# Splitting the last three tables' lookups into two column halves in a recommendation tower

### What does this kernel compute?

```python
e = jnp.stack([tbl_0[ids[:, 0]], ..., tbl_26[ids[:, 26]]], axis=1)      # (512, 27, 128)
z = all dot products e[b, i] . e[b, j] with i < j                         # (512, 351)
h = jnp.concatenate([z, dense_ctx], axis=1)                               # (512, 367)
h = jnp.maximum(h @ W_top1 + b_top1, 0.0)                                 # (512, 512)
h = jnp.maximum(h @ W_top2 + b_top2, 0.0)                                 # (512, 256)
y = h @ W_top3                                                            # (512, 1)
```

### Which lines change?

Tables 9, 10 and 11 make one-hots and products for the samples 0 to 255 (chunks 0 and 1) in the table stage; three further runs, numbered 12 to 14, make those for the samples 256 to 511. The one-hots of these runs (`late`, letter `o`) stand ahead of the first fill, their products (`v`) between the chunks' steps. Only the fills of chunks 2 and 3 wait for them. The step `pack` is cut in two, `flips` (`p`) and `rings` (`r`), and one gathered group and the second layers get other places in the order.

```diff
 ORDER = (
-    "wwgwwgwwgwwgwwwwgwwgwwgwwgwwgwwwwg"
-    "ffffpggffffTp1gffff2Tp1gg2gTffffp1T212"
+    "wwgwwgwwgwwgwwwwgwwgwwgwwwwgwwowwoog"
+    "ffffpvvgrffffpTgvv1rgvv2Tffffp1rggg2gTffffp1r2T12"
 )
...
+    LATE = 3
+    RUNS = WHOLE + LATE
...
+    def source(k):
+
+        return k if k < WHOLE else k - LATE
+
+    def columns(k):
+
+        return (0, B) if k < WHOLE - LATE else (0, B // 2) if k < WHOLE else (B // 2, B)
...
@@ TensorE, whole @@
+                low, high = columns(k)
...
-                    pe.wait_ge(made, k + 1)
+                    pe.wait_ge(made, source(k) + 1)
...
-                            ps[:].rearrange("d a b -> d (a b)")[:, 0:B],
-                            part[:, k % PARTBUFS, b * P:(b + 1) * P], onehot[:, k % PARTBUFS, b, :],
+                            ps[:].rearrange("d a b -> d (a b)")[:, 0:high - low],
+                            part[:, k % PARTBUFS, b * P:(b + 1) * P], onehot[:, k % PARTBUFS, b, 0:high - low],
...
@@ TensorE, fill @@
-                    wait_turns(pe, max([turn_at["group", n] for n in groups_of(c)] + [turn_at["whole", WHOLE - 1]]))
+                    wait_turns(pe, max([turn_at["group", n] for n in groups_of(c)] + [turn_at["whole", WHOLE - 1 if c < CHUNKS // 2 else RUNS - 1]]))
...
@@ VectorE, pack cut in two @@
-            def pack(c):
+            def flips(c):
...
+            def rings(c):
+
                 dve.wait_ge(rounds_closed, c + 1)
...
@@ VectorE, onehots @@
-                shape = [TP, len(blocks), B]
-                nc.vector.tensor_tensor(onehot[:, k % PARTBUFS, blocks[0]:blocks[-1] + 1, :],
-                                        ids_wide[:, k % TABLEBUFS, :].unsqueeze(1).to_broadcast(shape),
+                low, high = columns(k)
+                shape = [TP, len(blocks), high - low]
+                nc.vector.tensor_tensor(onehot[:, k % PARTBUFS, blocks[0]:blocks[-1] + 1, 0:high - low],
+                                        ids_wide[:, source(k) % TABLEBUFS, low:high].unsqueeze(1).to_broadcast(shape),
...
+            def late(k):
+
+                dve.wait_ge(product_done, 2 * (k - PARTBUFS + 1))
+                onehots(k, 0)
+                onehots(k, 1)
...
@@ ScalarE, whole @@
-                    nc.scalar.copy(rows_t[:, :, :, k].rearrange("d c b -> d (c b)"),
-                                   turn_banks[bank_at[turn_at["whole", k]]][:].rearrange("d a b -> d (a b)")[:, 0:B]
+                    low, high = columns(k)
+                    nc.scalar.copy(rows_t[:, low // P:high // P, :, source(k)].rearrange("d c b -> d (c b)"),
+                                   turn_banks[bank_at[turn_at["whole", k]]][:].rearrange("d a b -> d (a b)")[:, 0:high - low]
...
+            def late(k):
+
+                act.wait_ge(product_done, 2 * (k - PARTBUFS + 1))
+                distances(k)
+                onehots(k)
...
-            def pack(c):
+            def rings(c):
```

More of the change, by code:

```diff
@@ L34 @@
 ORDER = (
-    "wwgwwgwwgwwgwwwwgwwgwwgwwgwwgwwwwg"
-    "ffffpggffffTp1gffff2Tp1gg2gTffffp1T212"
-)
-STEPS = {"w": "whole", "g": "group", "f": "fill", "p": "pack", "T": "tiles", "1": "layer1", "2": "layer2"}
+    "wwgwwgwwgwwgwwwwgwwgwwgwwwwgwwowwoog"
+    "ffffpvvgrffffpTgvv1rgvv2Tffffp1rggg2gTffffp1r2T12"
+)
+STEPS = {"w": "whole", "g": "group", "f": "fill", "p": "flips", "r": "ring", "T": "tiles", "1": "layer1", "2": "layer2",
+         "v": "whole", "o": "late"}
 def slot_order(row_counts):
@@ L75, in dlrm_tower_kernel @@
     PARTBUFS = 3
+    LATE = 3
+    RUNS = WHOLE + LATE
+    assert LATE == PARTBUFS and LATE < TABLEBUFS
     AHEAD = PARTBUFS - 1
@@ L106, in dlrm_tower_kernel @@
         n = sum(step == STEPS[letter] for step, _ in plan)
-        plan.append((STEPS[letter], divmod(n, 2) if letter == "w" else divmod(n, FILLS) if letter == "f" else n))
-    assert [ORDER.count(x) for x in "wgfpT12"] == [2 * WHOLE, len(GROUPS), FILLS * CHUNKS] + 4 * [CHUNKS]
+        plan.append((STEPS[letter], divmod(n, 2) if letter in "wv" else divmod(n, FILLS) if letter == "f"
+                     else WHOLE + n if letter == "o" else n))
+    assert [ORDER.count(x) for x in "wvogfprT12"] == [2 * WHOLE, 2 * LATE, LATE, len(GROUPS), FILLS * CHUNKS] + 5 * [CHUNKS]
+    assert ORDER.rindex("w") < ORDER.index("v")
     turns = [(step, x[0] if step == "whole" else x) for step, x in plan
              if step in ("group", "tiles") or step == "whole" and x[1] == 1]
+    def source(k):
+        return k if k < WHOLE else k - LATE
+    def columns(k):
+        return (0, B) if k < WHOLE - LATE else (0, B // 2) if k < WHOLE else (B // 2, B)
     def groups_of(c):
@@ L472, in onehots @@
             def onehots(k, h):
-                dve.wait_ge(ids_wide_in[k], 16)
+                dve.wait_ge(ids_wide_in[source(k)], 16)
                 blocks = HALVES[h][:-1]
-                shape = [TP, len(blocks), B]
-                nc.vector.tensor_tensor(onehot[:, k % PARTBUFS, blocks[0]:blocks[-1] + 1, :],
-                                        ids_wide[:, k % TABLEBUFS, :].unsqueeze(1).to_broadcast(shape),
+                low, high = columns(k)
+                shape = [TP, len(blocks), high - low]
+                nc.vector.tensor_tensor(onehot[:, k % PARTBUFS, blocks[0]:blocks[-1] + 1, 0:high - low],
+                                        ids_wide[:, source(k) % TABLEBUFS, low:high].unsqueeze(1).to_broadcast(shape),
                                         row_ps[:, blocks[0]:blocks[-1] + 1].unsqueeze(2).to_broadcast(shape),
@@ L493, in _ @@
                 rest(k)
-            steps = {"whole": whole, "group": group, "pack": pack,
+            steps = {"whole": whole, "late": late, "group": group, "flips": flips, "ring": rings,
                      "layer1": layer1_, "layer2": layer2_}
@@ L532, in distances @@
             def distances(k):
-                act.wait_ge(ids_wide_in[k], 16)
+                act.wait_ge(ids_wide_in[source(k)], 16)
                 wait(act, act_onehot, k)
+                low, high = columns(k)
                 for i in range(ACT_BLOCKS):
                     b = DVE_BLOCKS + i
-                    nc.scalar.activation(distance[:, i, :], ids_wide[:, k % TABLEBUFS, :], ACT.Abs,
+                    nc.scalar.activation(distance[:, i, 0:high - low], ids_wide[:, source(k) % TABLEBUFS, low:high], ACT.Abs,
                                          bias=minus_row_no[:, b:b + 1]).then_inc(distance_made, 1)
@@ L544, in onehots @@
                 act.wait_ge(distance_made, ACT_BLOCKS * (k + 1))
-                nc.scalar.activation(onehot[:, k % PARTBUFS, DVE_BLOCKS:BLOCKS, :], distance[:], ACT.Relu,
-                                     bias=1.0, scale=-1.0).then_inc(act_onehot, 1)
-            def pack(c):
+                low, high = columns(k)
+                nc.scalar.activation(onehot[:, k % PARTBUFS, DVE_BLOCKS:BLOCKS, 0:high - low], distance[:, :, 0:high - low],
+                                     ACT.Relu, bias=1.0, scale=-1.0).then_inc(act_onehot, 1)
+            def late(k):
[3 more added lines that the diff above has]
+            def rings(c):
                 act.wait_ge(flips_done, PAIR * (c + 1))
@@ L578, in _ @@
                 onehots(k)
-            steps = {"whole": whole, "group": group, "pack": pack, "tiles": tiles, "layer1": layer1_}
+            steps = {"whole": whole, "late": late, "group": group, "ring": rings, "tiles": tiles, "layer1": layer1_}
             for n, (step, x) in enumerate(plan):
```

### Where does the old version spend its time?

How to read it: one execution, slowest core, us unless ns; L and a number is a source line. 1 busy time by engine, 2 the same in 40 slices (tenths; PEclk the granted TensorE clock), 3 DMA queues, 4 the chain that set the end, 5 groups by cost and what they waited for, 6 DMA issues and landing times.

```text
span 111.3 us, 2280 instructions
## 1 busy us (share of the span) xinstructions
PE 94.9 (85%) x933; PEld 79.7 (72%) x933; DVE 79.7 (72%) x83; ACT 68.5 (61%) x94; POOL 63.1 (57%) x67
## 2 busy tenths in 40 slices
PE   4977999869998999969996979598997969985980
PEld 4963868558876778748774778588996958975960
DVE  4099999999999999999999003949506933195512
ACT  5099899999999999999953040363701373027020
POOL 3777787867877778777777777777760000000000
PEclk9999999999999999999999999999999999999999
DMA  1899988878587685899222112221110000000000
GB/s 46 244 323 394 374 292 283 144 280 240 155 278 148 253 228 189 259 376 295 64 65 53 53 47 59 66 55 47 53 47 24 6 0 0 6 0 0 0 0 1
DMA packets 6930, 15.15 MB, mean 136 GB/s; under 512 B 1716, under 2 KB 2488, under 8 KB 6920
## 3 DMA queue, kind: packets, MB, share of 16 engines
q1 hardware_dynamic: 5000, 11.08, 31.1%
q0 software_dynamic: 1920, 3.94, 13.0%
HBM read 15.01 MB, written 0.00 MB: 135 GB/s over the span
## 4 chain that ended last, share of the span: by engine, by line
DVE 43%; PE 30%; issue 9%; DMA 9%; SPq 3%; ACT 3%; DVEq 0%
DVE onehot L477 22%; PE prod_ps L358 13%; DVE table_lo L469 10%; DMA table_sb<-in_tbl 9%; DVE table_sb L429 5%; PE mlp_ps_dve L395 5%; PE prod_ps L328 4%; PE turned_ps L383 2%; DVE rows_t L254 2%; SPq L268 2%; PE turned_ps L395 2%; PE mlp_ps_dve L383 1%; SPq L270 1%; PE mlp_ps_act L383 1%; PE turned_ps L370 1%
## 5 line engine op out<-in xcount | busy, mean ns | idle before, releaser
L301 POOL DMA_INDIRECT rows<-in_tbl,ids_sb x60 | 62.3, 1039 | 19.1 <-issue 17.4
L477 DVE TENSOR_TENSOR onehot<-ids_wide,mlp_ps_dve 128x1536 fp32r<-128x1536 int32 x24 | 40.9, 1745 | 3.2 <-DMA ids_wide<-in_ids_whole 3.2
L328 PE MATMUL prod_ps<-onehot,table_hi 128*128 128x512 f32 x64 | 18.0, 402 | 1.7 <-DVE onehot L477 1.6
L539 ACT ACTIVATE distance<-ids_wide,minus_row_no 128x512 f32<-128x512 int32 x24 | 16.0, 719 | 3.4 <-DMA ids_wide<-in_ids_whole 3.3
L328 PE MATMUL prod_ps<-onehot,table_lo 128*128 128x512 f32 x64 | 17.4, 393 | 0.1
L429 DVE STREAM_TRANSPOSE table_sb<-prod_ps 128x864 f32<-128x864 f32 x8 | 8.2, 1062 | 12.6 <-PE prod_ps L358 12.6
L411 ACT COPY packed<-table_sb 32x351 f32<-32x351 f32 x8 | 6.4, 804 | 16.9 <-DVE table_sb L433 10.7
L358 PE MATMUL prod_ps<-rows_t 128*59 128x54 f32 x512 | 14.7, 218 | 2.3 <-DVE table_sb L429 1.4
L358 PEld LDWEIGHTS prod_ps<-rows_t 128*59 128x59 f32 x512 | 14.2, 134 | 3.1 <-issue 1.8
L328 PEld LDWEIGHTS prod_ps<-onehot,table_hi 128*128 128x128 f32 x64 | 11.4, 188 | 4.9 <-issue 2.9
L469 DVE TENSOR_TENSOR table_lo<-table_sb,table_hi 128x1024 fp32r<-128x1024 f32 x12 | 14.5, 1216 | 0.0
(11 more groups left out here) (45 smaller groups left out, 92.3 us busy)
## 6 DMA issues: line engine op xcount, KB each, us to landing
table_sb<-in_tbl SPq DMA_DIRECT2D x12, 512.0 KB, 5.6
ids_wide<-in_ids_whole SPq DMA_DIRECT2D x12, 256.0 KB, 4.7
rows<-in_tbl,ids_sb POOLq DMA_INDIRECT x60, 4.1
w_sb<-in_w SPq DMA_DIRECT2D x1, 768.0 KB
w_sb<-in_w SPq DMA_DIRECT2D x1, 512.0 KB
w_sb<-in_w SPq DMA_DIRECT2D x1, 128.0 KB
b_sb<-in_b SPq DMA_DIRECT2D x1, 128.0 KB
packed_t<-in_dense SPq DMA_DIRECT2D x2, 10.0 KB
```

The source lines that it names most:

```text
L301: nc.gpsimd.indirect_dma_start(out=rows[:, c % ROWBUFS, slot - WHOLE, :], out_offset=None, in_=tables[slot][:, :], in_offset=bass.Indirect ...
L328: last = nc.tensor.matmul(ps[:].rearrange("d a b -> d (a b)")[:, 0:B], part[:, k % PARTBUFS, b * P:(b + 1) * P], onehot[:, k % PARTBUFS, b ...
L477: nc.vector.tensor_tensor(onehot[:, k % PARTBUFS, blocks[0]:blocks[-1] + 1, :], ids_wide[:, k % TABLEBUFS, :].unsqueeze(1).to_broadcast(sh ...
L539: nc.scalar.activation(distance[:, i, :], ids_wide[:, k % TABLEBUFS, :], ACT.Abs, bias=minus_row_no[:, b:b + 1]).then_inc(distance_made, 1)
```

### What were the times without the change?

| | before |
|---|---|
| time, median of 3 runs (lowest to highest) | 113.05 us (113.04 to 113.11) |
| the profiled execution: its own time, its span | 113.14 us, 111.3 us |
| TensorE matmul busy | 94.9 us, 85% of the span |
| TensorE weight load busy | 79.7 us, 72% |
| VectorE busy | 79.7 us, 72% |
| ScalarE busy | 68.5 us, 61% |
| GpSimd busy | 63.1 us, 57% |
| granted TensorE clock | 1.00 throughout |
| TensorE, VectorE, ScalarE busy in 10 to 55 us | 41.68, 45.00, 44.25 of 45.00 us |

### Did it help?

New time over old: 0.9785, so faster.

| | before | after |
|---|---|---|
| time, median of 21 runs (lowest to highest) | 113.1 us (113.0 to 113.61) | 111.0 us (110.51 to 112.75) |
| ratio after to before, 95% interval | | 0.9785 (0.9774 to 0.9797), so 110.7 us |
| a profiled execution: its own time, its span | 113.14 us, 111.3 us | 110.73 us, 108.8 us |
| TensorE matmul busy | 94.9 us | 94.9 us |
| VectorE busy | 79.7 us | 80.2 us |

In nine of the 21 executions after, TensorE's mean granted clock was 0.965 to 0.985 and the time 112.3 to 112.8 us, in the other twelve it was 0.995 or more; the ratio and the profile of the table's last column (mean 0.995) are of the latter kind. The busy times are almost those of before: nothing was saved, work was moved.

A forecast was written before the change was run, and what follows sets the result against it. VectorE's one-hots were taken to bound the table stage, TensorE with its gaps the stage behind the fills. First fill 6.7 us earlier, tail 4.2 us longer: -2.5 us, 113.05 to 110.6 us, with 8 chances in 10 for 109.4 to 112.3.

The forecast's parts named there:

- The first fill 6.7 us earlier: Table stage, ahead of the first fill: 5.2 + 0.55 + 2.4 - 1.4 us removed, so the fill starts 6.7 us earlier.
- VectorE's saving: Table stage: half the columns for three tables save VectorE 5.2 us, and a group copy moved behind the one-hots about 0.55.
- The other term: After the last one-hot: product from 3.93 to about 2.0 us, copy from 1.03 to 0.55, less time lost to waiting.
- expected waits: Ahead of the first fill: some 1.0 us (1.4 in the sum) lost to second-half one-hots and late one-hots queued on ScalarE.
- A half product costs half: TensorE: a product with half the columns takes about 2.0 us, against 3.93 us for a whole one.
- The way to slower that the prediction named: Matmuls held to weight loads: sixteen take 3.2 us, tail gains 3.6, time about 114.3; 0.12 for slower by over 0.2%.
- Late one-hots free on VectorE: Behind the table stage: the late one-hots cost VectorE 5.2 us, which fit into its wait for the first fills.
- The tail 4.2 us longer: From the first fill on: 6.5 us of added TensorE work less 2.3 us of filled gaps makes 4.2 us more.
- new TensorE work: Behind the first fill: three half products of 2.0 us each and one more group of transposes, 0.5 us; 6.5 us together.
- waits filled: TensorE's gaps before the second fill (1.4 us), first layer (1.2) and second layer (1.0): 2.3 of 3.6 us counted as filled.
- The 1.6 us before the last tiles: TensorE's gap of 1.6 us near the end of the tail, expected to stay in another form.
- new short waits: TensorE behind the first fill: short waits the new order makes, the reason only 2.3 of 3.6 us count as filled.

### Why was the prediction right, and which of its terms were not?

**Cause.** The changed kernel takes 110.7 us instead of 113.1 us, a ratio of 0.9785 (0.9774 to 0.9797), because one-hot work of VectorE left the stage that VectorE paces and went into a stage where it waits. This is shown: with VectorE's one-hots of the last three tables put back, and everything else as changed, the kernel took 117.31 us and the first fill started at 63.76 us instead of 58.12; about 1.0 of these 5.64 us is a stretch at a lower granted clock (an estimate from the rows of the trace). With the new order of steps alone it took 113.68 us, ratio to before 1.0048 (113.6 us without two runs of 115.3 us). With that order, and the last three tables' work for the samples 256 to 511 left out, it took 107.05 us. So 6.6 us were to be had from the table stage, 3.7 us were given back for the late work in the chunks' stage, and the order cost 0.5 us.

**The first fill 6.7 us earlier.** Measured 6.68 us, but two terms of the sum were wrong and cancelled, which is luck. The prediction took VectorE's saving as six halved one-hots plus a moved copy, 5.2 + 0.55 = 5.75 us; the last product started only 4.51 us earlier (59.78 to 55.27). It needs the first one-hot of its table to start, so only five halved ones lie ahead of it: by the chain's rows five times 1.68 less 0.87 us, and 0.47 us for the copy, 4.5 us in all. The sixth wasn't on the path before either: the second half of that product found its one-hot ready. The other term, the product and copy behind it, was put at 2.4 us less 1.4 us of expected waits (the prediction's text speaks of some 1.0 us, its sum takes off 1.4; with 1.0 the sum would be 7.15 us). The waits didn't come, and product and copy became 1.77 + 0.40 = 2.17 us shorter (the copy with the time up to the fill, 1.07 to 0.66 us).

**A half product costs half.** It nearly does: 2.16 us for sixteen matmuls with 256 columns against 3.93 us with 512. With the split kept and the steps in the old order, where 48 stand in one row, they take 5.78 us, 0.12 us each. The way to slower that the prediction named, a matmul held to its weight load so that sixteen take 3.2 us, did not occur. (Its own terms give 110.6 + 3.6 = 114.2 us and not 114.3 us, and it left out the 1.2 us that the last product ahead of the first fill would have lost too.) The Trainium skill, "TensorE: Matmul & The Clock Gate", section "Back-to-back issue gap", has N / 2.4 + 2.5 ns for an isolated matmul of N columns at the full clock, as an estimate 109 and 216 ns for 256 and 512; the trace, with 135 and 246 ns a matmul in the rows of sixteen and 120 ns in the row of 48, lies 10 to 24% above.

**Late one-hots free on VectorE.** They were, with 0.16 us to spare: they end at 61.64 us, the first fill at 61.80 us. One-hots of half the width ran 5.29 us for six, 0.88 us each, when they stood one behind the other; of the whole ones before, two took 3.41 us. The Trainium skill, "VectorE: DVE Perf Modes", section "The TRN2 errata — SBUF-src ops pay a fixed extra latency per instruction", has (N + 151) / 0.96 ns for an fp32 tensor_tensor add of N elements, as an estimate 957 ns for 768. The trace's single records agree (969 ns on average), but the instructions overlap, and the pace was 0.88 us.

**The tail 4.2 us longer.** Measured 4.21 us (43.35 to 47.56 us). The prediction counted 6.5 us of new TensorE work and 2.3 us of waits filled. TensorE's busy time in the tail rose by 6.2 us (37.84 to 44.02 us; the three late products are 6.19 us of the chain), and its idle time fell by 2.0 us (5.51 to 3.54 us): each term was 0.3 us too large, and the two misses cancel, which is luck again. Which waits would go was seen rightly: those before the second fill, the first layers and, down to 0.4 us, the second layer. The 1.6 us before the last tiles stayed in another form, as predicted: 0.8 us stand before the last first layer, and the way from the fourth fill to the end is only 0.12 us shorter. But the "new short waits" were mostly one long one. TensorE waited 2.0 us for a copy on ScalarE, which had hidden states and packing to do first, because three groups of transposes share two buffers; with the new order alone the trace has the same wait. With one of the three moved behind the second layer, the kernel took 109.37 us, 1.3 us less. That wait is a cost of the new order, not of the split.

**What the prediction did not see.** The new order earns nothing alone, but with the split it is needed for the gain. With the split and the old order the kernel took 114.9 us in its two runs at full clock (115.66 us the median of four): the earlier first fill ran into GpSimd, whose gathers follow each other at their own pace, 0.94 us each with 0.30 us between, and TensorE waited 4.0 us for their rows; the three late products in one block were paid in full, 5.78 us. That the order is worth about 4 us there (114.9 against 110.7 us) is shown; of its single letters only the third group's place, the 1.3 us above, was tried.

### What carries over to other kernels?

Where one engine paces a stage and waits in the next, look for output that the first consumer doesn't need yet, and make it in the wait: the gain is the pacing engine's time less what the receiving stage can't hide, here 6.6 less 3.7 us, and less the 0.5 us that the new order costs. Count only the instructions ahead of the one that gates, and ask of each stage that now starts earlier which other supplier, here the gathers, it will meet. When work is put between steps, look at the buffers they rotate through: a third user of two buffers waits for the slowest reader of the first.

### What did the runs show of the hardware?

In one profile of the changed kernel the clock fell after 1.96 us without a matmul: mean 0.64 of full speed over the next 4.56 us, so for most of that stretch the lower of its two levels, 1.2 GHz, and 1.35 us more than the same work took at full clock. In the other profile the same gap (2.0 us in the row of its group) was followed by full clock. With the late work left out, a profile of a run of 108.77 us, 1.7 us over the fastest, shows the same: that wait of 2.0 us, and behind it a mean of 0.65 over 4.93 us; with the new order alone, the wait of 2.0 us was followed by full clock. With that wait cut to two of 0.3 us in the changed kernel, all four runs stayed between 109.19 and 109.48 us. Whether the wait alone brings the fall is not shown; the kernel before has waits of up to 1.6 us and no such spread in 21 runs.
